# Two function table loads moved within ScalarE's list of a turn

## The chip, the cores and the metric

The kernel runs on one core of a Trainium2 chip. Its metric is the device time of one execution in microseconds (us). The kernel before takes 2738.34 us (median of 3 runs, 2737.69 to 2742.56). The page and the rows below come from one profiled execution of 2740.78 us, whose span in the trace is 2738.8 us; the 2.0 us between the two lie around the span.

## The reference

The input is x of shape (32, 750, 128): 32 clips of 750 rows. Three blocks follow one another for each clip:

```python
# 1: per clip, 8 heads of 16; only the 150 queries of largest norm per head stay, the others are set to 0
scores = einsum(q * mask, k) * scale;  attn = softmax(scores) @ v
h1 = layernorm(x + attn @ o_w + o_b);  ff = relu(h1 @ f1_w + f1_b) @ f2_w + f2_b
fused = layernorm(h1 + ff) + attn_out;  h = maxpool2(relu(conv3(fused)))          # 375 rows
# 2: on layernorm(h): a gated state-space scan beside a GELU network
xs, z = split(rmsnorm(x) @ W_in);  xs = silu(causal_conv4(xs));  dt = softplus(xs @ W_dt + b_dt)
y_ssm = (scan(xs, dt, xs @ W_B, xs @ W_C) + xs * D_param) * silu(z)
h = h + concat(y_ssm @ W_out, gelu(xn @ W_ffn1) @ W_ffn2) @ W_merge
# 3: on layernorm(h): 16 experts, each row to its best one, as far as that one's capacity allows
h = h + where(kept, expert(row), row) * route_probability
```

## The kernel before

A prologue ranks the queries of all clips (to about 200 us of the span). Then a pipeline of 34 turns runs; in turn i the attention of clip a = i, the feed-forward part and the convolution of clip b = i - 1, and block 2 and the routing of clip c = i - 2 run beside each other. Turns 3 to 30 are the body of a loop, the others are written out. All three clips are present in 30 turns; the turn after these has b and c only, the last one c only. A last part (`finish`, from about 2552 us) applies the experts and scatters the rows out.

Each engine has one list of steps per turn, in the order in which its function `turn` calls them, and it goes through that list strictly in order. Between engines, semaphores order the work: a step waits until the counts it needs are reached. The eight PSUM banks are shared out by hand: attention uses banks 0 to 3, the feed-forward part (clip b) banks 4 and 5, block 2 (clip c) banks 6 and 7. A bank is written again only after its reader has signalled, and this is where PE meets ScalarE.

The steps that the change and the prediction touch, with their lines in the profile:

- On ScalarE (ACT): `deviation(b, 1)` (a Ln at L1170, an Exp at L1173); `filter_in` copies the projected xs out of bank 7 (tile xp, L1207); `rectify(b, k)` is the k-th of four Relu evictions of the widened feed-forward (tile ff, L1177); `gates` does two GELUs out of bank 7 (tile g, L1213) and two Tanh (tile xs_sz, L1215 for z and L1217 for the filtered xs); `softplus` starts with Abs and Exp (L1223, L1225).
- The kernel loads a set of function tables ahead of the functions that need it: `gelu_and_others` for the GELUs, `natural_log_exp_and_others` for Ln and Exp. A turn therefore has two `ACT_TABLE_LOAD`: to the first set (L1210) and back (L1218). Between them run the two GELUs and the two Tanh.
- On TensorE (PE): `product` (L949) is one 128 x 375 matmul step of block 2, of `project` (tile w_in), `c_widen` (tile ffn) and others; `widen(b, k)` is L925; `scores(a, r)` is L830.
- On VectorE (DVE): `row_max(a, r)` (tile nmax, L1410) takes the row maxima of `scores(a, r)`; `normed(b, 1)` (L1471, L1474) makes the input of `widen`; `depthwise` (L1508, three of L1512) is the filter over xp; `silus` (L1523 to L1529) uses the two Tanh.

What waits for what around there, from the PE list of a turn:

```python
if C: project(c)         # xs into bank 7, z into bank 6
if C: c_widen(c, 0)      # bank 7: waits for filter_in's xp
if A: scores(a, 1)       # waits for row_max(a, 0)
if Bb: widen(b, 0)       # banks 4, 5: waits for normed(b, 1)
if A: scores(a, 2)       # waits for row_max(a, 1)
if C: c_widen(c, 1)      # bank 7: waits for the first GELU
if Bb: widen(b, 1)       # waits for rectify(b, 0)
if A: scores(a, 3)       # waits for row_max(a, 2)
if Bb: widen(b, 2)       # waits for rectify(b, 1)
if C: time_steps(c)      # waits for both silus of c
if Bb: widen(b, 3)       # waits for rectify(b, 2)
if A: scores(a, 4)       # waits for row_max(a, 3)
```

VectorE's list there is: row_max 0, normed, row_max 1, depthwise, row_max 2, silus, row_max 3, softplus, row_max 4.

Of the kernel before, what the change touches and what calls it, by code (L numbers as in the profile page):

```python
# [516 lines left out]
def layers(nc, part, v):  # L517
# [132 lines left out]
    with nc.Block() as block:  # L650
# [460 lines left out]
        def _(act):  # L1111
# [9 lines left out]
            def copy_keys(a):  # L1121
                act.wait_ge(sA["k_done"], a + 1)
                act.activation(kt[:, :, :], ps[:, 2:4, 0:LH], ACT.Identity, bias=col("k_b")).then_inc(sA["kt_ready"], 1)

            def copy_queries(a):
                act.wait_ge(sA["qv_done"], a + 1)
                act.activation(qtok[:, :, :].rearrange("p (b c) d -> p b c d", b=3),
                               ps[0:LC, 0:3, :].rearrange("p b (c n) -> p b c n", c=2)[:, :, :, 0:128],
                               ACT.Copy).then_inc(sA["q_ready"], 1)

            def copy_max_rows(a):
                act.wait_ge(sA["nrow_done"], a + 1)
                act.activation(nrow[:, :], ps[:, 0, 0:PQ], ACT.Copy).then_inc(sA["nrow_ready"], 1)

            def exps(a, c):
                act.wait_ge(sA["st_done"], NL * a + c + 1)
                act.activation(probt[:, c, :, :], ps[0:LC, 0:NP, 0:PQ], ACT.Exp).then_inc(sA["prob_ready"], 1)  # L1137
# [24 lines left out]
            def squares(b, k):  # L1162
                act.wait_ge(sB[f"center{k}"], b + 1)
                bias = {} if k == 1 else {"bias": f2_bc[:, 0:1]}
                act.activation(bsq[:, :, :], ps[:, 4:6, 0:LH], ACT.Square, **bias).then_inc(sB[f"squared{k}"], 1)  # L1165
                act.activation(cen[:, :, :], ps[:, 4:6, 0:LH], ACT.Identity, **bias).then_inc(sB[f"cen{k}"], 1)  # L1166

            def deviation(b, k, steps):
                act.wait_ge(sB[f"var{k}"], b + 1)
                act.activation(bsq[:, :, :], ps[:, 4:6, 0:LH], ACT.Ln, bias=eps5[:, 0:1])\  # L1170
                   .then_inc(sB["b_act"], 1)
                act.wait_ge(sB["b_act"], steps.next())
                act.activation(bsq[:, :, :], bsq[:, :, :], ACT.Exp, scale=-0.5).then_inc(sB[f"rstd{k}"], 1)  # L1173

            def rectify(b, k):
                act.wait_ge(sB["f1_done"], NF * b + k + 1)
                act.activation(ff[:, k], ps[:, 4:6, 0:LH], ACT.Relu, bias=vec[:, F1B + k:F1B + k + 1])\  # L1177
                   .then_inc(sB["ff_ready"], 1)
# [8 lines left out]
            def c_square(c, k):  # L1187
                act.wait_ge(sC["c_center"], 2 * c + k + 1)
                act.activation(csq[:, :], ps[:, 6, 0:T], ACT.Square).then_inc(sC["c_squared"], 1)

            def block_scale(c, steps):

                act.wait_ge(sC["c_var"], 2 * c + 1)
                act.activation(xn[:, :], ps[:, 7, 0:T], ACT.Ln, bias=eps11[:, 0:1], scale=1.0 + 1e-6)\
                   .then_inc(sC["c_act"], 1)
                act.wait_ge(sC["c_act"], steps.next())
                act.activation(xn[:, :], xn[:, :], ACT.Exp, scale=-0.5).then_inc(sC["c_rstd"], 1)

            def c_deviation(c, k, steps):
                act.wait_ge(sC["c_var"], 2 * c + k + 1)  # L1200
                act.activation(csq[:, :], ps[:, 7, 0:T], ACT.Ln, bias=eps5[:, 0:1]).then_inc(sC["c_act"], 1)
                act.wait_ge(sC["c_act"], steps.next())
                act.activation(csq[:, :], csq[:, :], ACT.Exp, scale=-0.5).then_inc(sC["c_rstd"], 1)

            def filter_in(c):
                act.wait_ge(sC["xs_done"], c + 1)
                act.activation(xp[:, 3:T + 3], ps[:, 7, 0:T], ACT.Copy).then_inc(sC["xp_ready"], 1)  # L1207

            def gates(c):
                act.preload_act_table_set("gelu_and_others")  # L1210
                for k in range(2):
                    act.wait_ge(sC["g_done"], 2 * c + k + 1)
                    act.activation(g[:, k, :], ps[:, 7, 0:T], ACT.Gelu).then_inc(sC["g_ready"], 1)  # L1213
                act.wait_ge(sC["z_proj"], c + 1)
                act.activation(sz, ps[:, 6, 0:T], ACT.Tanh, scale=0.5).then_inc(sC["th_z"], 1)  # L1215
                act.wait_ge(sC["c_ready"], c + 1)
                act.activation(xs, c_[:, :], ACT.Tanh, scale=0.5).then_inc(sC["th_c"], 1)  # L1217
                act.preload_act_table_set("natural_log_exp_and_others")  # L1218

            def softplus(c):  # L1220

                act.wait_ge(sC["dt_done"], c + 1)
                act.activation(ee_ep[:, :], ps[:, 6, 0:T], ACT.Abs, bias=col("b_dt")).then_inc(sC["abs_ready"], 1)  # L1223
                act.wait_ge(sC["abs_ready"], c + 1)
                act.activation(ee_ep[:, :], ee_ep[:, :], ACT.Exp, scale=-1.0).then_inc(sC["e_ready"], 1)  # L1225

            def states(c):
                act.wait_ge(sC["bc_done"], c + 1)
                act.activation(bt[:, :], ps[0:DS, 7, 0:T], ACT.Copy).then_inc(sC["bt_ready"], 1)
                act.activation(ct[:, :], ps[DS:2 * DS, 7, 0:T], ACT.Copy).then_inc(sC["ct_ready"], 1)  # L1230

            def logarithm(c):
                act.wait_ge(sC["w1_ready"], c + 1)
                act.activation(lw_la[:, :], w1_cum[:, :], ACT.Ln).then_inc(sC["lw_ready"], 1)

            def decays(c):
                act.wait_ge(sC["cum_ready"], c + 1)
                act.activation(t2_en[:, :], w1_cum[:, :], ACT.Exp, scale=-1.0).then_inc(sC["en_ready"], 1)
                act.activation(ee_ep[:, :], w1_cum[:, :], ACT.Exp).then_inc(sC["ep_ready"], 1)

            def copy_scaled(c):
                act.wait_ge(sC["scl_turned"], c + 1)
                act.activation(sct[:, :, :], ps[0:LC, 6, 0:384].rearrange("p (c d) -> p c d", c=NT), ACT.Copy)\
                   .then_inc(sC["sct_ready"], 1)

            def route_exp(c):
                act.wait_ge(sC["lg_ready"], c + 1)
                act.activation(ex[:, :, :], lg[:, :, :], ACT.Exp).then_inc(sC["ex_ready"], 1)
# [21 lines left out]
            def turn(a, b, c, more=True):  # L1270
                A, Bb, C = a is not None, b is not None, c is not None
                if C: c_square(c, 0)
                bsteps = Steps(b, 2) if Bb else None
                csteps = Steps(c, 3) if C else None
                if A: copy_keys(a)
                if A: copy_queries(a)
                if C: block_scale(c, csteps)
                if C: c_deviation(c, 0, csteps)
                if Bb: squares(b, 1)
                if Bb: deviation(b, 1, bsteps)  # L1280
                if C: filter_in(c)
                if Bb: rectify(b, 0)
                if C: gates(c)
                if Bb: rectify(b, 1)
                if Bb: rectify(b, 2)
                if C: softplus(c)
                if C: states(c)
                if Bb: rectify(b, 3)
                if C: logarithm(c)
                if Bb: squares(b, 2)  # L1290
                if A: copy_max_rows(a)
                if C: decays(c)
                if A: exps(a, 0)
                if C: copy_scaled(c)
                if A: exps(a, 1)
                if A: exps(a, 2)
                if Bb: deviation(b, 2, bsteps)
                if A: exps(a, 3)
                if C: copy_hn(c)
                if C: c_square(c, 1)  # L1300
                if A: exps(a, 4)
                if C: c_deviation(c, 1, csteps)
                if A: exps(a, 5)
                if C: route_exp(c)
                if A: copy_attended(a)
                if C: own_rows(c)
                if A: copy_heads(a)
                if A and more: copy_x(a + 1)
                if Bb: pool_out(b)
                if A: attention_out(a)  # L1310
                if A: copy_late(a)
                for steps in (bsteps, csteps):
                    if steps:
                        steps.end()
# [572 lines left out]
```

## Time and profile before

| | us |
|---|---|
| median of 3 runs | 2738.34 |
| profiled execution | 2740.78 |
| its span | 2738.8 |
| PE busy | 2321.3 (85% of the span) |
| DVE busy | 1682.3 (61%) |
| ACT busy | 1250.3 (46%) |
| POOL busy | 1551.3 (57%) |
| ACT_TABLE_LOAD at L1210 and at L1218 | 32 each, 41.1 each, 1283 ns one |

A busy time is the sum of the stretches in which an engine executes. The span is divided among the turns; a turn with all three clips takes about 72 us. The mean granted TensorE clock is 0.912 of its full 2.4 GHz; it falls to half of that (1.2 GHz) in short stretches of most turns. In a timeline row the number in brackets is the time that the engine stood idle just before it, and what ended that idle time.

### The profile page before, as it was taken

Reading aid. Unit: us, or ns where it says so; the run is one execution under the profiler, and the core shown is the slowest. Engines: PE = TensorE matmul, PEld = TensorE weight load, DVE = VectorE, ACT = ScalarE, POOL = GpSimd, SP = SyncE. Lnnn points to the kernel's source line nnn. Section 1 sums busy time; section 2 is a strip of 40 time slices with the busy share of each in tenths; the row PEclk is TensorE's granted clock in tenths of the full one; section 3 lists DMA queues with packets and bytes.
Section 4 is the critical chain, followed back from the end, with each engine's and each line's share of the span. In section 5 each row is a group of like instructions: output and inputs, shape, how many; then the busy total and the mean of one; then the engine's idle time right before and its main releaser. Section 6 shows DMA issues by size and latency. Waiting matters only on the chain. (4 is left out here: it accounts for less than half of the span.)

```text
span 2738.8 us, 46536 instructions
## 1 busy us (share of the span) xinstructions
PE 2321.3 (85%) x16776; PEld 1321.6 (48%) x16776; DVE 1682.3 (61%) x3372; ACT 1250.3 (46%) x1848; POOL 1551.3 (57%) x1842
## 2 busy tenths in 40 slices
PE   9668999898999999999999899889998898886452
PEld 5334544554455555555555545544554555543341
DVE  2674766666676666666666666666666666664110
ACT  6323545455544454554455454555444545553110
POOL 2343656666666665665665666666666665300477
PEclk9868999999999999999999999999999999997655
DMA  9124401111111111111111111111111111100640
GB/s 219 42 82 128 122 25 32 37 40 40 40 40 40 40 40 39 39 39 39 38 38 33 26 28 27 37 36 36 36 36 36 36 36 36 31 5 4 168 110 12
DMA packets 139922, 134.90 MB, mean 49 GB/s; under 512 B 17489, under 2 KB 134661, under 8 KB 137958
## 3 DMA queue, kind: packets, MB, share of 16 engines
q1 hardware_dynamic: 123494, 123.43, 17.7%
q0 software_dynamic: 16384, 10.90, 1.7%
q8 instruction: 27, 0.44, 0.1%
q14 instruction: 17, 0.14, 0.0%
HBM read 100.91 MB, written 42.85 MB: 52 GB/s over the span
## 5 line engine op out<-in xcount | busy, mean ns | idle before, releaser
L713 POOL TENSOR_SCALAR pick<-kept_iota,place 125x150 f32<-125x150 f32 x1488 | 1243.3, 854 | 80.2 <-PE ps L815 53.0
L743 POOL DMA_INDIRECT slots<-rows,slot x96 | 116.9, 1218 | 872.3 <-DVE slot L1687 777.1
L1410 DVE TENSOR_REDUCE nmax<-ps 100x4 f32<-100x1500 f32 x192 | 329.5, 1716 | 92.8 <-PE ps L830 89.2
L1137 ACT ACTIVATE probt<-ps 125x1200 f32<-125x1200 f32 x192 | 224.7, 1170 | 93.9 <-PE ps L853 89.8
L925 PE MATMUL ps<-cen,f1w 128*128 128x375 f32 x512 | 211.1, 538 | 41.5 <-ACT ff L1177 30.0
L850 PE MATMUL ps<-bq,kt 32*125 32x300 f32 x1536 | 167.3, 508 | 42.1 <-ACT probt L1137 24.5
L1177 ACT ACTIVATE ff<-ps,vec 128x750 f32<-128x750 f32 x128 | 113.4, 886 | 180.2 <-PE ps L925 176.6
L830 PE MATMUL ps<-kt,bq 32*100 32x375 f32 x1536 | 176.4, 529 | 15.9 <-DVE nmax L1410 12.1
L934 PE MATMUL ps<-ff,f2c 128*128 128x375 f32 x512 | 171.7, 477 | 0.0
L925 PEld LDWEIGHTS ps<-cen,f1w 128*128 128x128 f32 x512 | 97.1, 205 | 149.6 <-ACT ff L1177 70.2
L1852 POOL DMA_INDIRECT out<-done,ids x128 | 127.6, 997 | 58.4 <-issue 36.2
L1165 ACT ACTIVATE bsq<-ps,f_bc 128x750 f32<-128x750 f32 x32 | 28.4, 887 | 232.2 <-PE ps L934 232.2
L943 PE MATMUL ps<-fused,cw 128*128 128x374 f32 (+1 forms) x384 | 131.8, 493 | 0.9 <-DVE fused L1479 0.4
L916 PE MATMUL ps<-bsq,mean 128*128 128x375 f32 x256 | 129.3, 640 | 2.6 <-ACT cen L1166 2.6
L934 PEld LDWEIGHTS ps<-ff,f2c 128*128 128x128 f32 x512 | 96.8, 189 | 64.6
L862 PE MATMUL ps<-probt,vx 125*32 125x150 f32 x3072 | 118.4, 316 | 2.5 <-ACT probt L1137 2.5
L850 PEld LDWEIGHTS ps<-bq,kt 32*125 32x125 f32 x1536 | 65.1, 199 | 112.9 <-ACT probt L1137 64.3
L830 PEld LDWEIGHTS ps<-kt,bq 32*100 32x100 f32 x1536 | 53.1, 166 | 128.8 <-issue 72.4
L949 PE MATMUL ps<-xn,ffn 128*128 128x375 f32 x128 | 61.9, 567 | 56.9 <-ACT g L1213 56.9
L862 PEld LDWEIGHTS ps<-probt,vx 125*32 125x32 f32 x3072 | 104.1, 120 | 12.2 <-ACT probt L1137 4.0
L1266 ACT ACTIVATE rows<-ps,m 125x128 f32<-125x128 f32 x96 | 36.9, 454 | 156.5 <-DVE m L1673 156.5
L815 PE MATMUL ps<-pick,qtok 125*32 125x300 f32 x1536 | 103.6, 418 | 0.7 <-issue 0.7
(303 smaller groups left out, 4562.0 us busy)
## 6 DMA issues: line engine op xcount, KB each, us to landing
spread<-place_scratch SPq DMA_DIRECT2D x64, 585.9 KB
spread<-place_scratch SPq DMA_DIRECT2D x64, 293.0 KB
slots<-empty SPq DMA_DIRECT2D x8, 1950.0 KB, 21.0
held<-slots SPq DMA_DIRECT2D x16, 975.0 KB
p_xin<-in_x SPq DMA_DIRECT2D x32, 336.0 KB
xin<-in_x SPq DMA_DIRECT2D x32, 336.0 KB
out<-rows SPq DMA_DIRECT2D x32, 187.5 KB
out<-done,ids POOLq DMA_INDIRECT x128, 2.2
```

What stands on the lines that cost most here:

```text
L713: last = pool.tensor_scalar(pick[:, c, KTOP * h:KTOP * h + KTOP], kept_iota[0:LC, :], place[:, c, h:h + 1], None, ALU.is_equal)
L743: pool.indirect_dma_start(out=slots_d[:, :], out_offset=bass.IndirectOffsetOnAxis(ap=slot[:, k:k + 1], axis=0), in_=rows[:, k, :], in_offs ...
L830: last = pe.matmul(ps[0:QC, j, 0:LH], bq[p, QC * m:QC * m + QC], kt[p, n, :], start=True, stop=True)
L850: pe.matmul(ps[0:LC, j, 0:PQ], flat[p, LC * c:LC * c + LC], bq[p, :], start=True, stop=False)
L862: last = pe.matmul(ps[32 * j:32 * j + 32, 0, KTOP * s:KTOP * s + KTOP], vx[:, c, 2 * j + s, :], probt[:, c, j, KTOP * s:KTOP * s + KTOP], ...
L916: last = pe.matmul(ps[:, 4 + n, 0:LH], mean[:, :], bsq[:, n, :], start=True, stop=True)
L925: last = pe.matmul(ps[:, 4 + n, 0:LH], f1w[:, 128 * k:128 * k + 128], hid[:, n, :], start=True, stop=True)
L934: last = pe.matmul(ps[:, 4 + n, 0:LH], f2c[:, k, :], ff[:, k, n, :], start=False, stop=(k == NF - 1))
L943: last = pe.matmul(ps[:, 4 + n, 0:m], cw[:, k, :], fused[:, a + k:a + k + m], start=(k == 0), stop=(k == 2))
L1137: act.activation(probt[:, c, :, :], ps[0:LC, 0:NP, 0:PQ], ACT.Exp).then_inc(sA["prob_ready"], 1)
L1410: dve.tensor_reduce(nmax[:, n, m, :], ps[0:QC, 0:NP, 0:LH], AX.X, ALU.max, negate=True)\
L1852: pool.indirect_dma_start(out=flat, out_offset=bass.IndirectOffsetOnAxis(ap=ids[:, e, t + k:t + k + 1], axis=0), in_=done[:, u % NY, k, :] ...
```

## The change

The two loads leave the function `gates` and become steps of ScalarE's `turn`. The load of the GELU set stands between `deviation(b, 1)` and `filter_in` instead of after `rectify(b, 0)`. The load of the Ln and Exp set stands after `rectify(b, 1)` instead of before it. Nothing else is changed; the lists of the other engines are the same.

```diff
             def gates(c):
-                act.preload_act_table_set("gelu_and_others")
                 for k in range(2):
                     act.wait_ge(sC["g_done"], 2 * c + k + 1)
                     act.activation(g[:, k, :], ps[:, 7, 0:T], ACT.Gelu).then_inc(sC["g_ready"], 1)
...
                 act.activation(xs, c_[:, :], ACT.Tanh, scale=0.5).then_inc(sC["th_c"], 1)
-                act.preload_act_table_set("natural_log_exp_and_others")
...
                 if Bb: deviation(b, 1, bsteps)
+                if C: act.preload_act_table_set("gelu_and_others")
                 if C: filter_in(c)
                 if Bb: rectify(b, 0)
                 if C: gates(c)
                 if Bb: rectify(b, 1)
+                if C: act.preload_act_table_set("natural_log_exp_and_others")
                 if Bb: rectify(b, 2)
```

ScalarE's list in the first turn that has all three clips, from the Exp of `deviation(b, 1)` on, before:

```order
L1173 ACTIVATE bsq<-bsq 128x750
L1207 ACTIVATE xp<-ps 128x375
L1177 ACTIVATE ff<-ps,vec 128x750
L1210 ACT_TABLE_LOAD
L1213 ACTIVATE g<-ps 128x375 x2
L1215 ACTIVATE xs_sz<-ps 128x375
L1217 ACTIVATE xs_sz<-c 128x375
L1218 ACT_TABLE_LOAD
L1177 ACTIVATE ff<-ps,vec 128x750 x2
L1223 ACTIVATE ee_ep<-ps,vec 128x375
```

The first load stands between `rectify(b, 0)` and the first GELU, the second between the last Tanh and `rectify(b, 1)`.

The same stretch of ScalarE's list now (lines below `gates` have moved up by one or two):

```order
L1173 ACTIVATE bsq<-bsq 128x750
L1279 ACT_TABLE_LOAD
L1207 ACTIVATE xp<-ps 128x375
L1177 ACTIVATE ff<-ps,vec 128x750
L1212 ACTIVATE g<-ps 128x375 x2
L1214 ACTIVATE xs_sz<-ps 128x375
L1216 ACTIVATE xs_sz<-c 128x375
L1177 ACTIVATE ff<-ps,vec 128x750
L1284 ACT_TABLE_LOAD
L1177 ACTIVATE ff<-ps,vec 128x750
L1221 ACTIVATE ee_ep<-ps,vec 128x375
```

The first load has moved up past `rectify(b, 0)` and `filter_in`, the second down past `rectify(b, 1)`. There are as many loads as before, two in a turn; the copy of xp and the first two Relu evictions now stand between them too.

## Rows read from the trace of the kernel before

**Rows 1.** Waits of the whole span: total us, times, longest us.

```profile
PE ps L949 <- ACT g L1213: 56.9, 32, 2.8
```

**Rows 2.** Timeline of PE, 489 to 524 us: start, us, line, tiles, [idle before].

```profile
493.24 0.90 PE L949 MATMUL ps<-xn,ffn 128*128 128x375 f32 x2
494.06 0.89 PE L830 MATMUL ps<-kt,bq 32*100 32x375 f32 x8
495.23 1.53 PE L925 MATMUL ps<-cen,f1w 128*128 128x375 f32 x4 [0.28 <-DVE cen L1474]
496.86 0.89 PE L830 MATMUL ps<-kt,bq 32*100 32x375 f32 x8
499.53 0.90 PE L949 MATMUL ps<-xn,ffn 128*128 128x375 f32 x2 [1.78 <-ACT g L1213]
500.27 1.43 PE L925 MATMUL ps<-cen,f1w 128*128 128x375 f32 x4
501.62 0.89 PE L830 MATMUL ps<-kt,bq 32*100 32x375 f32 x8
503.98 1.53 PE L925 MATMUL ps<-cen,f1w 128*128 128x375 f32 x4 [1.47 <-ACT ff L1177]
```

**Rows 3.** Timeline of ACT in the same stretch.

```profile
491.97 0.83 ACT L1173 ACTIVATE bsq<-bsq 128x750 f32<-128x750 f32 x1
492.71 0.48 ACT L1207 ACTIVATE xp<-ps 128x375 f32<-128x375 f32 x1
496.80 0.89 ACT L1177 ACTIVATE ff<-ps,vec 128x750 f32<-128x750 f32 x1 [3.62 <-PE ps L925]
497.70 1.28 ACT L1210 ACT_TABLE_LOAD   x1
499.00 0.48 ACT L1213 ACTIVATE g<-ps 128x375 f32<-128x375 f32 x1
...
501.75 1.28 ACT L1218 ACT_TABLE_LOAD   x1
503.04 0.89 ACT L1177 ACTIVATE ff<-ps,vec 128x750 f32<-128x750 f32 x1
```

**Rows 4.** Timeline of DVE in the same stretch.

```profile
495.09 1.71 DVE L1410 TENSOR_REDUCE nmax<-ps 100x4 f32<-100x1500 f32 x1
496.72 0.47 DVE L1508 TENSOR_SCALAR c<-xp,vec 128x375 f32<-128x375 f32 x1
...
499.06 1.71 DVE L1410 TENSOR_REDUCE nmax<-ps 100x4 f32<-100x1500 f32 x1
501.36 0.41 DVE L1523 TENSOR_SCALAR xs_sz<-xs_sz 128x375 f32<-128x375 f32 x1 [0.59 <-ACT xs_sz L1215]
...
503.14 1.71 DVE L1410 TENSOR_REDUCE nmax<-ps 100x4 f32<-100x1500 f32 x1
```

**Rows 5.** Timeline of ACT: the first load in three other turns.

```profile
351.52 1.28 ACT L1210 ACT_TABLE_LOAD   x1
...
569.77 1.28 ACT L1210 ACT_TABLE_LOAD   x1
...
2384.55 1.28 ACT L1210 ACT_TABLE_LOAD   x1
```

**Rows 6.** Windows of 4 us after the first GELU; PEclk is the granted clock.

```profile
281.00:285.00 4.00, 3.80 (x10) 1.87 (x14) 3.24 (x5) 2.98 (x6) 4.00 (x7) 0.62 1.09 296
...
2241.00:2245.00 4.00, 4.00 (x14) 1.69 (x13) 2.83 (x5) 3.02 (x5) 4.00 (x6) 0.57 0.00 0
```

**Rows 7.** Windows of 4 us after the second load, same columns, in the other turns.

```profile
432.00:436.00 4.00, 4.00 (x12) 1.85 (x12) 1.90 (x3) 2.45 (x5) 4.00 (x7) 1.00 0.00 0
...
2391.00:2395.00 4.00, 4.00 (x12) 1.75 (x12) 1.81 (x4) 2.55 (x5) 0.00 (x0) 1.00 0.00 0
```

**Rows 8.** Timeline of PE in a turn whose clock falls, 1362 to 1381 us.

```profile
1370.78 2.64 PE L925 MATMUL ps<-cen,f1w 128*128 128x375 f32 x4
...
1373.35 1.31 PE L830 MATMUL ps<-kt,bq 32*100 32x375 f32 x8
```

## The prediction

> **What bounds the kernel now.** I read three views in this order: who waited for whom over the whole span, then the timelines of PE, ScalarE and VectorE in one turn, then the granted clock after the pauses found there. PE is the busiest engine, so its pauses are what there is to win. The view of waits shows one that concerns a load: the second `c_widen` waits for the first GELU, 32 times, 56.9 us in all, 1.78 us each [rows 1]. The timeline of a turn near 490 us shows why. `widen(b, 0)` ends at 495.23 + 1.53 = 496.76 [rows 2]; ScalarE evicts it from 496.80 to 497.69, loads the GELU tables from 497.70 to 498.98, and computes the GELU from 499.00 to 499.48 [rows 3]; PE goes on at 499.53 after a pause of 1.78 [rows 2]. A second pause of 1.47 stands before `widen(b, 2)` at 503.98 [rows 2]: `rectify(b, 1)` starts at 503.04 only, right behind the second load (501.75 to 503.03) [rows 3], though its matmuls ended at 500.27 + 1.43 = 501.70 [rows 2]. Both loads thus stand on PE's path, once per turn.
>
> **The change, part by part.** Thirty turns have all three clips; I work out the one of the rows and take it for all. A load takes 1.28 us, with 0.01 to 0.02 us on either side [rows 3], and it also ends the overlap of neighbours: xp starts 0.09 us before the Exp ahead of it has ended (492.71 against 491.97 + 0.83) [rows 3].
>
> First load, new place. The Exp ends at 492.80; the load runs to 494.10; xp goes from 494.11 to 494.59 instead of 492.71 to 493.18, that is 1.40 us later [rows 3]. Behind it on ScalarE stands only xp until the widening ends, but xp is waited for: by `c_widen(c, 0)`, hence by all that follows on PE, and by `depthwise` on VectorE. So a new pause of about 1.35 us opens on PE ahead of `c_widen(c, 0)`, which starts at 494.64 instead of 493.24; `scores(a, 1)` at 495.47 instead of 494.06; it ends at 496.36 [rows 2].
>
> `widen(b, 0)` follows 0.81 us after the start of the scores (their 0.89 less the 0.08 by which neighbours on PE overlap, 501.62 against 501.70 [rows 2]), at 496.28; its input was ready for 495.23, so it is 1.05 late, not 1.40. It ends at 497.81. `rectify(b, 0)` runs from 497.85 to 498.74, the GELU starts at once, 0.1 us before that end, and is done at 499.12. `c_widen(c, 1)` starts at 499.17 instead of 499.53: the first pause of 1.78 is gone and 0.36 of it is left as gain, since 1.40 has moved ahead.
>
> Second load. `widen(b, 1)` starts 0.74 after `c_widen(c, 1)` [rows 2], at 499.91, and ends at 501.34; ScalarE has done its GELU and Tanh by then, so `rectify(b, 1)` runs from 501.38 to 502.27, 1.66 us earlier than before [rows 3]. The load follows to 503.57. Behind it waits `rectify(b, 2)`, whose matmuls are not done before 504.5 (below): there the load is covered by PE's own work, with about 0.9 us to spare.
>
> What is late next: VectorE. `row_max(a, 1)` started at 495.09, when `normed` let it [rows 4]; now it waits for `scores(a, 1)`, starts at 496.43 and ends at 498.14. `depthwise` takes 2.34 to the start of the next row maximum (496.72 to 499.06) [rows 4], so `row_max(a, 2)` runs from 500.40 to 502.11. `scores(a, 3)` needs the bank that it reads and starts at 502.16 instead of 501.62 [rows 2]. `widen(b, 2)` follows 0.81 later, at 502.97, instead of 503.98 [rows 2]. That is the term: 1.0 us per turn. The check on the next step: the silus and `row_max(a, 3)` take 1.79 and 1.71 [rows 4], from 502.02 to 505.5, while `scores(a, 4)` comes at 507.3, so VectorE doesn't bind again. From there all engines follow PE, 1.0 us earlier. PE's pauses in the stretch change from 0.28 + 0.10 + 1.78 + 1.47 to about 1.35 + 0.39 + 0.08 + 0.83, the same 1.0.
>
> The turn after these (clips b and c only) has the same two waits with more of the first, 2.8 us [rows 1]; I count 1.0 for it too. In the last turn nothing waits for a ScalarE load: 0. Sum: 31 x 1.0 = 31 us.
>
> The clock. In 13 of the 30 turns the granted clock falls from 2.4 to 1.2 GHz right after the pause of 1.78 us (about 0.6 in the 4 us after the GELU) [rows 6]; in the 17 others it does not fall there, nor after the pause of 1.47, where it reads 1.00 each time [rows 7]. The new longest pause, 1.35, is shorter than that 1.47, so I expect no fall after it, and the fall after 1.78 to go. Its direct worth is small: `widen(b, 1)` and `scores(a, 3)` are then slower by 2.64 - 1.43 and 1.31 - 0.89, 1.63 us [rows 2, 8], but that lies beside the load that holds up `widen(b, 2)` anyway. Turns differ, though. An undisturbed turn takes 569.77 - 497.70 = 72.07 us, and the 28 turns from 351.52 to 2384.55 took 72.61 each [rows 3, 5]: 0.54 x 28 = 15 us more than 28 undisturbed ones. How much of this hangs on those falls the trace doesn't separate; the ends are -15 (all of it goes) and +15 (as much again comes, since every stretch will meet the clock elsewhere). I take -5, nearer to nothing.
>
> At this one place a rule speaks against the change. The rows show no cost of a load but its own 1.28 us and 0.03 around it [rows 3]. The Trainium skill, page "ScalarE: Activation LUTs", section "What ACT_TABLE_LOAD costs", adds a drain of about 1.38 us to every switch and budgets 2.66 us. The trace disagrees at the two places where loads stand now; with that drain at the new first place the estimate would be 1.0 - 1.38 = -0.38 us per turn, a loss of 12 us. Its counterpart from rows is the last rival below.
>
> Total: 2740.8 - 31 - 5 = 2704.8 for an execution like the profiled one. The median of the runs lies 2.4 us lower, so 2702.4; I say 2703.
>
> **Rivals.** (1) More goes: all of the excess of 15 us, so 2738.3 - 31 - 15 = 2692. For it: only the pause of 1.78 is seen to be followed by the fall, and it vanishes. Against: the clock also falls elsewhere in the turn, which the change leaves alone. (2) Less goes: the shifted turns meet the falls more often and give back up to the 15: 2738.3 - 31 + 15 = 2722. For it: whether a fall follows the same pause of 1.78 differs from turn to turn, so it hangs on when the turn comes, and the turn length changes. (3) No change: the gain per turn is paid back later in the turn, by VectorE's chain from `scores(a, 4)` on, for instance: 2738. Against: that chain starts with scores that come 1.0 earlier, and no step of it waits for anything that stays where it was.
>
> (4) Slower, the clock: it falls after the new pause of 1.35 us. There the slow stretch would hit `c_widen(c, 0)`, `scores(a, 1)` and `widen(b, 0)`, and the path through `row_max(a, 1)` has no slack, so the 1.63 us count in full. One such fall costs more than the 1.0 won; it decides from 1.0 / 1.63 = 61% of the turns on. In all thirty: 30 x 0.63 = 19, so 2738 + 19 = 2757. For it: the pause sits close to the 1.47. Against: [rows 7]. (5) Slower, the load: ahead of xp the engine has to empty for as long again as a load takes, 1.28 us; then the term is 1.0 - 1.28 = -0.28, 31 x 0.28 = 9 us, 2747. Against: a load that follows a Relu and one that follows a Tanh both start within 0.02 us [rows 3].
>
> **How the numbers follow.** Forecast (2693 to 2713): 0.55. Rival 1: 0.20. Rival 2, up to 2733: 0.14. Rival 3: 0.05. Rival 4: 0.04. Rival 5: 0.02. The range for 8 in 10 goes from 2686, a little beyond rival 1, to 2722, the end of rival 2 that the rows give. A difference of 0.2%, 5.5 us, is about what a measurement of this kernel can tell. Faster takes the forecast and rivals 1 and 2, 0.89; same takes rival 3 and the part of rival 4 near its point of decision, 0.06; slower the rest, 0.05.
>
> **What would show it.** In the timeline of the changed kernel: the load right behind the Exp, xp 1.40 us later, a pause of about 1.35 ahead of the first `c_widen`; the wait of `c_widen` for a GELU down from 1.78 to 0.1; `rectify(b, 1)` with no load ahead of it; `scores(a, 3)` waiting about 0.8 for the row maximum, a new entry among the waits; the second load ended before `rectify(b, 2)`; an undisturbed turn of about 71.05 us. I am wrong if ScalarE shows idle time before the moved load, if the clock falls after the new pause, or if `widen(b, 2)` comes less than 0.6 us earlier.

## The result, and the profile after

The changed kernel takes 2698.64 us (median of 4 runs, 2696.32 to 2702.17), the kernel before 2740.45 us in the same measurement (4 runs, 2737.69 to 2745.54). The ratio is 0.985, with a 95% interval of 0.9838 to 0.9861: 1.5% faster. The forecast was 2703 us; it started from 2738.3 us for the kernel before, 2.1 less than in this measurement. The profiled execution takes 2696.95 us with a span of 2695.0, 43.8 less than before.

PE in the turn that corresponds to the one shown of before (columns as in [rows 2]):

```profile
488.05 0.90 PE L949 MATMUL ps<-xn,ffn 128*128 128x375 f32 x2 [1.36 <-ACT xp L1207]
488.88 0.89 PE L830 MATMUL ps<-kt,bq 32*100 32x375 f32 x8
489.70 1.53 PE L925 MATMUL ps<-cen,f1w 128*128 128x375 f32 x4
491.61 0.89 PE L830 MATMUL ps<-kt,bq 32*100 32x375 f32 x8 [0.38 <-DVE nmax L1410]
492.58 0.90 PE L949 MATMUL ps<-xn,ffn 128*128 128x375 f32 x2
...
495.58 0.89 PE L830 MATMUL ps<-kt,bq 32*100 32x375 f32 x8 [0.84 <-DVE nmax L1410]
496.40 1.53 PE L925 MATMUL ps<-cen,f1w 128*128 128x375 f32 x4
```

The pauses of [rows 2] ahead of the second `c_widen` (1.78) and of `widen(b, 2)` (1.47) are gone. In their place stand 1.36 ahead of the first `c_widen`, which now waits for xp, and 0.38 and 0.84 ahead of `scores(a, 2)` and `scores(a, 3)`, which wait for row maxima.

ScalarE in the same turn (against [rows 3]):

```profile
485.37 0.83 ACT L1173 ACTIVATE bsq<-bsq 128x750 f32<-128x750 f32 x1
486.22 1.28 ACT L1279 ACT_TABLE_LOAD   x1
487.52 0.48 ACT L1207 ACTIVATE xp<-ps 128x375 f32<-128x375 f32 x1
491.27 0.89 ACT L1177 ACTIVATE ff<-ps,vec 128x750 f32<-128x750 f32 x1 [3.27 <-PE ps L925]
492.05 0.47 ACT L1212 ACTIVATE g<-ps 128x375 f32<-128x375 f32 x1
...
494.78 0.89 ACT L1177 ACTIVATE ff<-ps,vec 128x750 f32<-128x750 f32 x1
495.68 1.28 ACT L1284 ACT_TABLE_LOAD   x1
497.97 0.89 ACT L1177 ACTIVATE ff<-ps,vec 128x750 f32<-128x750 f32 x1 [1.00 <-PE ps L925]
```

The first load starts 0.02 us after the Exp, and xp 0.02 us after the load. The GELU follows `rectify(b, 0)` at once. The second load ends at 496.96, 1.01 us before `rectify(b, 2)` can start; matmuls cover it.

The same in the view of waits (total us, times, longest; PEld is the loading of weights ahead of a matmul), first of the kernel before, then of the changed one:

```profile
PEld ps L949 <- ACT g L1213: 76.8, 32, 3.4
...
PE ps L830 <- DVE nmax L1410: 12.1, 6, 2.6
```

```profile
PE ps L830 <- DVE nmax L1410: 48.8, 66, 2.6
...
PE ps L949 <- ACT xp L1207: 43.1, 31, 2.4
...
PEld ps L949 <- ACT g L1212: 24.4, 32, 2.1
```

The waits for row maxima have grown, and PE's wait for xp is new among the 120 largest. Only the weight loads ahead of the second `c_widen` still wait for the GELU, a third as long as before; the matmuls themselves, the row of [rows 1], are no longer among the 120 largest.

The 28 turns from the second to the last but one of those with all three clips, as one window for each kernel: before, then changed (start:end, length, busy us of PE, PEld, DVE, ACT and POOL, granted clock, DMA share, GB/s):

```profile
332.52:2365.47 2032.95, 1850.13 (x13890) 1032.24 (x13889) 1374.60 (x2773) 1021.32 (x1512) 1275.02 (x1484) 0.96 0.14 36
```

```profile
331.33:2322.07 1990.74, 1817.67 (x13890) 1018.87 (x13889) 1380.83 (x2773) 1021.60 (x1512) 1333.21 (x1484) 0.98 0.14 37
```

A turn went from 72.61 to 71.10 us, 1.51 less, and the granted clock from 0.96 to 0.98. Of the 43.8 us these turns hold 42.2. The first and the last of the thirty give 1.3 and 1.0; the turn with b and c only takes 61.26 instead of 61.23; 0.7 is lost ahead of and behind the turns. The experiments split the 1.51 us into work that is no longer waited for and clock.

### The profile page after: what moved, and what is told of

It reads as the page before. It is cut to its first block and busy times, and to the rows that moved or that the text cites. A ratio compares the mean times of both kernels' runs of the same rounds, so it can differ in the third digit from the quotient of the medians.

```text
span 2695.0 us, 46536 instructions
## 1 busy us (share of the span) xinstructions
PE 2285.7 (85%) x16776; PEld 1307.0 (48%) x16776; DVE 1688.8 (63%) x3372; ACT 1250.6 (46%) x1848; POOL 1612.9 (60%) x1842
## 5 line engine op out<-in xcount | busy, mean ns | idle before, releaser
L713 POOL TENSOR_SCALAR pick<-kept_iota,place 125x150 f32<-125x150 f32 x1488 | 1309.0, 900 | 80.0 <-issue 61.5
L850 PE MATMUL ps<-bq,kt 32*125 32x300 f32 x1536 | 165.4, 502 | 42.0 <-ACT probt L1137 24.5
L925 PE MATMUL ps<-cen,f1w 128*128 128x375 f32 x512 | 195.6, 504 | 4.9 <-DVE cen L1474 2.8
L925 PEld LDWEIGHTS ps<-cen,f1w 128*128 128x128 f32 x512 | 91.2, 193 | 101.1 <-issue 35.5
L862 PE MATMUL ps<-probt,vx 125*32 125x150 f32 x3072 | 126.5, 330 | 2.5 <-ACT probt L1137 2.5
L850 PEld LDWEIGHTS ps<-bq,kt 32*125 32x125 f32 x1536 | 64.9, 199 | 112.4 <-ACT probt L1137 64.3
L916 PE MATMUL ps<-bsq,mean 128*128 128x375 f32 x256 | 113.9, 573 | 2.6 <-ACT cen L1166 2.6
L1843 DVE TENSOR_TENSOR done<-ps,held 120x512 f32<-120x512 f32 x32 | 22.1, 692 | 133.4 <-DMA out<-done,ids 123.3
```

Of the source, the lines that this page charges most:

```text
L713: last = pool.tensor_scalar(pick[:, c, KTOP * h:KTOP * h + KTOP], kept_iota[0:LC, :], place[:, c, h:h + 1], None, ALU.is_equal)
L850: pe.matmul(ps[0:LC, j, 0:PQ], flat[p, LC * c:LC * c + LC], bq[p, :], start=True, stop=False)
L862: last = pe.matmul(ps[32 * j:32 * j + 32, 0, KTOP * s:KTOP * s + KTOP], vx[:, c, 2 * j + s, :], probt[:, c, j, KTOP * s:KTOP * s + KTOP], ...
L916: last = pe.matmul(ps[:, 4 + n, 0:LH], mean[:, :], bsq[:, n, :], start=True, stop=True)
L925: last = pe.matmul(ps[:, 4 + n, 0:LH], f1w[:, 128 * k:128 * k + 128], hid[:, n, :], start=True, stop=True)
```

## The experiments

Theory P says that the fall of the clock after the pause of 1.78 us carries the 15 us by which the turns of before exceed those that the prediction calls undisturbed (72.07 us), and goes with that pause. Theory L says that the falls land by the length of the turn, whatever that pause does. Ratios are to the kernel before on the same chip. Its median differs from chip to chip, from 2740 to 2747 us, and the traces of the changed kernels stand beside one trace of before, so that a difference of traces can be some microseconds off. A turn without low clock is read from the shortest turns of a trace; one with a single fall near max_rows (`max_rows` is L837 on PE) takes about 1.5 us more in every trace that has both.

### The first load alone (e1_first_only)

```diff
 gates(c):
-    act.preload_act_table_set("gelu_and_others")
 turn:
+    if C: act.preload_act_table_set("gelu_and_others")
     if C: filter_in(c)
```

> Only the first load is moved (ahead of the copy of xp); the second stays ahead of rectify(b, 1). Both theories: the wait of the second c_widen for the GELU goes from 1.78 to 0.1 us, a pause of 1.36 opens ahead of the first c_widen, and rectify(b, 1) is still held up by the second load, so that an undisturbed turn wins 0.3 to 0.4 us (31 turns: about 11 us). Theory P (the fall of the clock after the pause of 1.78 carries the 15 us by which turns exceed undisturbed ones): that excess goes too, about 2714 us. Theory L (which turns meet a low clock hangs on the length of the turn, not on that pause): the excess stays or lands anywhere between 0 and 1 us per turn, about 2729 us.

Measured: 2721.75 us, ratio 0.9919 (0.9896 to 0.9942). PE:

```profile
431.08 0.90 PE L949 MATMUL ps<-xn,ffn 128*128 128x375 f32 x2
...
435.53 1.53 PE L925 MATMUL ps<-cen,f1w 128*128 128x375 f32 x4 [0.56 <-ACT ff L1177]
```

`widen(b, 2)` still waits for the eviction behind the second load. A turn without a fall takes 70.24 us, against 70.55 for the kernel before (below): 0.31 won. No fall follows the place of the GELU in any turn. The mean turn is 1.51 above the one without a fall, against 2.06 before. By the ratio the kernel is 22 us faster (16 to 29): theory P's 27 lies inside that interval, theory L's 12 outside.

### The second load alone (e2_second_only)

```diff
 gates(c):
-    act.preload_act_table_set("natural_log_exp_and_others")
 turn:
     if Bb: rectify(b, 1)
+    if C: act.preload_act_table_set("natural_log_exp_and_others")
```

> Only the second load is moved (behind rectify(b, 1)); the first stays between rectify(b, 0) and the GELU, with its pause of 1.78 us. Worked out by the rows of the kernel before: rectify(b, 1) from 501.74 instead of 503.04, widen(b, 2) at 502.68 instead of 503.98, so an undisturbed turn wins 1.3 us, more than with both moves (0.91 measured): 40 us in 31 turns. Theory P: the falls after the pause of 1.78 stay, and now cost up to 1.2 us each since nothing hides them, and the excess of 15 us stays: about 2715 us. Theory L: about 2700 us, with falls after the pause in some turns that cost nothing in sum.

Measured: 2718.43 us, ratio 0.9918 (0.9893 to 0.9942), as theory P said. PE, in a turn without a fall:

```profile
428.55 0.90 PE L949 MATMUL ps<-xn,ffn 128*128 128x375 f32 x2 [1.78 <-ACT g L1213]
...
431.69 1.53 PE L925 MATMUL ps<-cen,f1w 128*128 128x375 f32 x4 [0.16 <-ACT ff L1177]
```

The pause of 1.47 shrinks to 0.16 and a turn without a fall takes 69.22 us, 1.33 less than before: more than the 0.92 of both moves together. Yet the kernel is slower than the changed one. The pause of 1.78 stayed, in 12 of 28 turns the clock falls after it, and the pause of 1.47, beside which the slow matmuls lay, is gone: these turns take 73.8 to 74.1 us.

### The first load behind xp (e3_load_after_xp)

```diff
 turn, against the changed kernel:
-    if C: act.preload_act_table_set("gelu_and_others")
     if C: filter_in(c)
+    if C: act.preload_act_table_set("gelu_and_others")
     if Bb: rectify(b, 0)
```

> The second load as in the changed kernel, the first between the copy of xp and rectify(b, 0), where ScalarE of the kernel before stands idle for 3.62 us. Both theories: the load is hidden, xp keeps its time, the GELU ends at 498.1 instead of 499.5, widen(b, 2) starts 2.3 us earlier than before, now held by row_max(a, 2); an undisturbed turn of 69.8 us, 70 us less in 31 turns. Theory P adds the 15 us of excess: about 2655 us. Theory L: 2655 to 2685 us. If the load at the new place of the changed kernel cost nothing on the path, it would equal the changed kernel, 2699 us.

Measured: 2665.24 us, ratio 0.9722 (0.9702 to 0.9741), faster than both kernels. ScalarE:

```profile
485.97 0.48 ACT L1207 ACTIVATE xp<-ps 128x375 f32<-128x375 f32 x1
486.46 1.28 ACT L1280 ACT_TABLE_LOAD   x1
490.06 0.89 ACT L1177 ACTIVATE ff<-ps,vec 128x750 f32<-128x750 f32 x1 [2.31 <-PE ps L925]
```

The load lies in idle time; 2.31 us of it are left behind the load. PE's pauses in the stretch are now 0.28, 0.36 and 0.55, and a turn without a fall takes 68.19 us, 2.36 less than before, where 2.3 was expected. So the first load's new place in the changed kernel was not free: it gave back 1.44 us per turn that this place keeps.

### No loads (e4_no_loads)

```diff
 gates(c):
-    act.preload_act_table_set("gelu_and_others")
-    act.activation(g[:, k, :], ps[:, 7, 0:T], ACT.Gelu)
+    act.activation(g[:, k, :], ps[:, 7, 0:T], ACT.Relu)
...
-    act.activation(xs, c_[:, :], ACT.Tanh, scale=0.5)
-    act.preload_act_table_set("natural_log_exp_and_others")
+    act.activation(xs, c_[:, :], ACT.Relu, scale=0.5)
```

> Left out: the two GELUs and two Tanh of a turn are Relu instead, and no table load stands in a turn; everything else as in the kernel before. It shows what the loads cost in all. If the loads are hidden where the third kernel of this set puts them, the two are equal within 5 us; if a load costs ScalarE something even in idle time (a drain, or a slower instruction behind it), this one is faster by 30 us or more for each us that it costs per turn.

Measured: 2667.46 us, ratio 0.9716 (0.9683 to 0.9748), and 68.18 us for a turn without a fall. It equals e3: by the turns without a fall, the loads cost nothing where they stand there. The medians agree as well, though they can't tell less than about 9 us.

### Matmuls in the pause of 1.78 us (e5_fill_gelu_pause)

```diff
 PE's turn, kernel before:
+    if A and Bb and C: fill(sB["ff_ready"], NF * b + 1, 4, 6)
     if C: c_widen(c, 1)
+def fill(sem, count, bank, n):
+    pe.wait_ge(sem, count)
+    for _ in range(n):
+        pe.matmul(ps[:, bank, 0:128], ident[:, :], ident[:, :], start=True, stop=True)
```

> The kernel before, with six matmuls of 128 columns whose result is not used, issued on TensorE in the pause of 1.78 us ahead of the second c_widen (into bank 4, once rectify(b, 0) has read it). Both loads stay where they were. The six take about 1.4 us and end before the GELU, so a turn without low clock is as long as before (70.5 us; 72.06 with one fall). Theory P (the fall after that pause carries the excess of turns over 72.06 us, 15 us in all): no fall there any more and the excess goes, about 2725 us. Theory L (it hangs on the length of the turn, which is kept): turns of 73.7 and 74.1 us stay, with no fall at the GELU, 2735 to 2743 us.

Measured: 2730.93 us, ratio 0.994 (0.9918 to 0.9963). The loads are where they were, and the pause is filled with work of no use; that alone makes the kernel faster by about 16 us (10 to 23), as theory P said. No fall follows the GELU in any turn. By the traces, which come from two chips, the mean turn is 72.29 instead of 72.61 us, so that only 9 of the 15 us of excess are gone, and five turns of 73.4 to 73.5 stay, with two falls later in the turn. So theory P holds for 9 us at least and perhaps for all of the excess; whether a part is left for theory L isn't shown.

### Matmuls around max_rows, then ahead of the logits (e6_fill_max_pause, e7_fill_more)

```diff
 PE's turn, kernel e3:
+    fill(sA["max_ready"], 2 * NM * a + 2 * NM, 1, 3)
     if A: max_rows(a)
+    fill(sA["max_ready"], 2 * NM * a + 2 * NM, 1, 2)
     if A: turned_scores(a, 0)
...
+    fill(sB["rstd2"], b + 1, 4, 3)          # e7 only
     if C: logits(c)
```

> The third kernel of the first set (first load behind xp), with unused matmuls of 128 columns in the pauses of 0.82 and 0.51 us around max_rows, three and two (into bank 1). There the clock falls in most turns, and a fall costs 1.53 us (69.73 against 68.19 us). If the pause makes the fall, nearly all turns take 68.2 us: 1.8 us x 28 less, about 2615 us. If the fall comes from the thin matmuls around (25 columns of the array short, 3 rows of weights), it stays: about 2665 us. If it only moves to the next pauses (0.44 and 0.76 us, 14 us later), 2640 to 2665 us.

> As the kernel before it in this set, with three more unused matmuls in the pause of 0.76 us ahead of the logits (bank 4). If falls that are avoided at max_rows move to that pause, this kernel is faster than the one before it by up to 1.5 us in each such turn; if none moves, the two are equal within 5 us, about 2615 us.

Measured: 2618.69 us, ratio 0.9529 (0.9508 to 0.955), and 2608.01 us, ratio 0.9494 (0.9472 to 0.9516). PE of e3, then of e7, at the same place (L1058 is the filling; the trace counts two for each of its matmuls):

```profile
507.79 1.53 PE L1001 MATMUL ps<-ct,bt 32*125 32x375 f32 x6
510.14 0.31 PE L837 MATMUL ps<-ident,npart 100*128 100x100 bf16 x3 [0.82 <-DVE npart L1424]
510.96 0.79 PE L850 MATMUL ps<-bq,kt 32*125 32x300 f32 x8 [0.51 <-ACT nrow L1133]
```

```profile
500.36 1.53 PE L1001 MATMUL ps<-ct,bt 32*125 32x375 f32 x6
501.82 0.94 PE L1058 MATMUL ps<-ident 128*128 128x128 f32 x6
502.70 0.31 PE L837 MATMUL ps<-ident,npart 100*128 100x100 bf16 x3
502.85 0.68 PE L1058 MATMUL ps<-ident 128*128 128x128 f32 x4
503.52 0.79 PE L850 MATMUL ps<-bq,kt 32*125 32x300 f32 x8
```

From the start of L1001 to that of L850 it is 3.17 us in e3 and 3.16 in e7: the filling delays nothing. In e6 the clock falls in 4 of 28 turns instead of 20, all four after the pause of 0.76 us ahead of the logits; in e7 it falls in none:

```profile
328.13:2237.54 1909.41, 1834.76 (x14337) 1047.08 (x14337) 1371.37 (x2773) 1018.88 (x1512) 1329.23 (x1484) 1.00 0.15 39
```

That is 68.19 us per turn, at a granted clock of 1.00. This is the fastest version, 5.1% below the kernel before.

### The first load twice, and two different loads (e8_load_twice, e9_two_loads)

```diff
 turn, changed kernel:
+    if C: act.preload_act_table_set("gelu_and_others")     # e8
+    if C: act.preload_act_table_set("exp_and_others")      # e9
     if C: act.preload_act_table_set("gelu_and_others")
     if C: filter_in(c)
```

> The changed kernel with the first load issued twice in a row at its new place. If a load costs its 1.28 us and no more, and xp has no slack there, xp comes 1.29 us later again, a turn without low clock goes from 69.6 to 70.9 us and the kernel to about 2699 + 31 x 1.28 = 2739 us. If every load also drains the engine (1.4 us more), 2780 us. If xp had slack at that place, 2699 us.

> The changed kernel with a further load, of another set (exp_and_others), right ahead of the GELU set's at its new place. In the run that issued the same set twice the trace has one load per turn there, so it measured nothing. If a load costs its 1.28 us and xp has no slack, xp comes 1.3 us later again and a turn without low clock takes 70.9 instead of 69.6 us: 31 x 1.3 = 40 us more than the changed kernel, a ratio of 0.995 to 1.005 to the kernel before. If each load also drains the engine (1.4 us more), a ratio of about 1.015. If xp had slack, 0.983 as the changed kernel.

The first measured nothing new: 2696.89 us, ratio 0.9818 (0.9797 to 0.9839), since of two equal loads only one is in the program (ScalarE's groups of instructions: busy us, mean ns, idle us before):

```profile
L1279 ACT ACT_TABLE_LOAD x32 | 41.1, 1283 | 0.6
```

It is a repetition of the changed kernel, 0.3% from the first measurement's ratio. The second: 2774.18 us, ratio 1.0088 (1.0064 to 1.0112). ScalarE, then PE:

```profile
573.78 1.28 ACT L1279 ACT_TABLE_LOAD   x1
575.07 1.28 ACT L1280 ACT_TABLE_LOAD   x1
576.36 0.48 ACT L1207 ACTIVATE xp<-ps 128x375 f32<-128x375 f32 x1
```

```profile
576.90 0.90 PE L949 MATMUL ps<-xn,ffn 128*128 128x375 f32 x2 [2.65 <-ACT xp L1207]
577.73 1.05 PE L830 MATMUL ps<-kt,bq 32*100 32x375 f32 x8
578.70 2.87 PE L925 MATMUL ps<-cen,f1w 128*128 128x375 f32 x4
```

Each load takes 1.29 us from start to start, and no drain follows. The Trainium skill's rule of a further 1.38 us per switch ("ScalarE: Activation LUTs", "What ACT_TABLE_LOAD costs") is not what happens here. The pause ahead of the first `c_widen` grows by the same 1.29, from 1.36 to 2.65: no slack there. A turn with a single fall takes 72.43 us, hence 70.9 without, as expected; but after a pause of 2.65 the clock falls in 20 of 28 turns, and `widen(b, 0)` takes 2.87 instead of 1.53 us. That is the mechanism of the prediction's rival 4, here at a longer pause, and the expected ratio had not counted it. Rival 4's price was too high: two turns in which the clock falls there and nowhere else take 71.80 and 71.86 us, 0.9 more than 70.9 and not 1.63.

### The change with the clock kept high (e10_after_filled, e11_before_filled)

The changed kernel with the filling of e7, and the kernel before with the fillings of e5 and e7.

> The changed kernel with the unused matmuls around max_rows and ahead of the logits, so that the clock stays high there. Turns of 69.6 us throughout, 1.5 x 28 = 41 us less than the changed kernel: ratio to the kernel before about 0.968. Together with the next run it shows what the change is worth when the clock plays no part.

> The kernel before with the unused matmuls around max_rows, ahead of the logits and in the pause of 1.78 us, so that the clock stays high in all three. Turns of 70.5 us throughout, 2.1 x 28 = 58 us less than the kernel before: ratio about 0.979. The changed kernel filled in the same way is to be faster by 0.9 x 31 = 28 us; if the clock were the whole reason for its gain, the two would be equal.

Measured: 2657.63 us, ratio 0.9671 (0.9653 to 0.969), and 2682.16 us, ratio 0.9767 (0.9744 to 0.979). The 28 turns of e10, then of e11:

```profile
332.14:2281.70 1949.56, 1835.69 (x14337) 1046.72 (x14337) 1383.44 (x2773) 1021.63 (x1512) 1330.10 (x1484) 1.00 0.15 38
```

```profile
329.14:2304.46 1975.32, 1879.87 (x14673) 1086.94 (x14673) 1376.55 (x2773) 1022.21 (x1512) 1302.47 (x1484) 1.00 0.14 37
```

At a clock of 1.00 on both sides a turn takes 69.63 and 70.55 us. The change is worth 0.92 us per turn without the clock, 26 of the 42.2 us of these 28 turns. The other 16 are clock: low clock cost 72.61 - 70.55 = 2.06 us per turn before and costs 71.10 - 69.63 = 1.47 now. The medians of the two filled kernels, on one chip, differ by 24.5 us.

## Why the prediction was right

**The first load's move** came out as worked out. xp starts 0.02 after a load of 1.28; the pause ahead of `c_widen(c, 0)` is 1.36 (1.35 forecast); the pause ahead of `scores(a, 2)` is 0.38 (0.39). Alone it is worth 0.31 (e1).

**The second load's move** too: `rectify(b, 1)` follows the Tanh with no load between, the load then ends 1.01 us before it would be in the way (0.9 forecast). Alone it is worth 1.33, so the two moves don't add up: the row maxima that the first one delays become the bound of the second.

**What is late next** was named rightly: `scores(a, 3)` waits 0.84 for `row_max(a, 2)` (0.83 forecast).

**The size of the term** was 0.92 instead of 1.0 per turn. From the stretch itself 0.97 comes out (3.63 us of pauses before, 2.66 now: 1.36, 0.38, 0.08 and 0.84); VectorE's chain to `max_rows` gives back the rest: PE's pause there, which waits for its npart, grew from 0.82 to 0.89 (the first row is before, the second now).

```profile
519.21 0.31 PE L837 MATMUL ps<-ident,npart 100*128 100x100 bf16 x3 [0.82 <-DVE npart L1424]
```

```profile
511.70 0.31 PE L837 MATMUL ps<-ident,npart 100*128 100x100 bf16 x3 [0.89 <-DVE npart L1424]
```

One operation of that chain took 0.55 us before and takes 0.62 now:

```profile
511.27 0.55 DVE L1548 TENSOR_TENSOR t_en<-t_en,ee_ep 128x375 f32<-128x375 f32 x1
```

```profile
503.70 0.62 DVE L1548 TENSOR_TENSOR t_en<-t_en,ee_ep 128x375 f32<-128x375 f32 x1
```

Why it takes longer was not tried.

**The turn with b and c only** was counted at 1.0 and gave nothing; its windows (busy time and count of each engine, granted clock, DMA) show a lower clock than before, first the kernel before, then the changed one:

```profile
2435.20:2496.40 61.20, 43.41 (x123) 22.43 (x122) 27.98 (x69) 25.69 (x42) 4.27 (x4) 0.86 0.01 2
```

```profile
2390.80:2452.00 61.20, 43.78 (x123) 23.24 (x121) 28.04 (x68) 25.51 (x42) 4.29 (x4) 0.83 0.01 2
```

Two windows of 61.20 us each, at 0.86 and at 0.83; whether this is the cause was not tested. Together with the smaller term, 31 us of work became about 28.

**The clock** was the term mis-sized: 5 us taken, 16 measured. The prediction had the ends, -15 and +15, and chose a third of the first without a row for it. Its scale was off too. The turn of 72.07 us that it calls undisturbed holds a fall itself, at max_rows (window of before; the granted clock is the third number from the end):

```profile
520.00:524.00 4.00, 3.97 (x19) 2.43 (x19) 2.97 (x6) 2.09 (x3) 4.00 (x5) 0.62 0.00 0
```

A turn without a fall takes 70.55 us, so low clock cost 2.06 x 28 = 58 us before and costs 41 now; the 15 us were only what came on top of one fall per turn. For the same reason its sign, an undisturbed turn of about 71.05, is met by turns with one fall (70.95 to 71.16), while turns without any take 69.63.

The direct worth of a fall after the GELU was small, as worked out: of the 28 turns 12 have it, and four of these take 72.20 to 72.27 us, 0.2 more than the usual 72.06. The other eight take 73.7 to 74.1. In each of them a second low stretch follows the one at max_rows, at once or at the logits, as in none of the 16 turns without a fall after the GELU, and these eight hold the 15 us. e5, which fills the pause and leaves the loads, takes 9 to 16 us away. How the fall after the GELU brings on the later one, and how much of the 16 us moved with the length of the turn, was not shown; falls elsewhere stay in traces without any long pause: e3 still loses 69.97 - 68.19 = 1.78 us per turn to them. The forecast of no fall after 1.35 held in all turns. Rival 1, "all of the excess goes", came nearest on the clock. The time stayed above its 2692 because the work came out 3 us smaller, 0.7 was lost around the turns, and the median of the runs lies 1.7 above the profiled execution where 2.4 below was taken. That the total lies so near to 2703 with the clock term off by 11 us is partly luck: the same three ran the other way. Why the remaining falls cost 1.47 us per turn in the changed kernel and 1.74 in e5, with the same pauses behind them, stays open.

**The price of a load**, 1.28 us and no drain, is shown by e4 and e9.

## What to carry to other kernels

Put a table load where its engine waits for another one anyway, behind the last result that others wait for and ahead of the next input: the same load cost 1.4 us per turn one place earlier and nothing one place later. Before summing two edits, look whether the delay of one makes a new bound for the other. And read the granted clock after every pause of TensorE, in the turn taken as undisturbed too. Beside its length a pause can cost what the slow matmuls behind it cost: here 1.5 us at max_rows, but only 0.2 where they lay beside a load that held PE up anyway. A few matmuls of no use can save it.

## What the runs showed of the hardware

In e3 a pause of 0.82 and one of 0.51 us around three small matmuls were followed by a fall of the granted clock from 2.4 to 1.2 GHz in 20 of 28 turns; a turn with only that fall took 1.5 us more. Five short matmuls in these pauses (e6) left none there, and in 4 turns a fall after a pause further on; three more in that pause (e7) left none in the 28 turns. The two kernels are faster than e3 by 2.0 and 2.3% by their ratios to the kernel before (1.7 and 2.1% by the times, which come from two chips), with no useful work moved. In e7 that is 1.78 us per turn, more than the better place of the first load (1.44) or the move of the second alone (1.33) was worth. A pause of 1.36 was followed by a fall in no turn, one of 1.78 in 13 of 30, one of 2.65 in 20 of 28.
